# First attention of a two-layer transformer kernel: all five parts of scaling a head pair's last query block made in one go on VectorE

### Which function is being tuned?

```python
def _L0_attn_ref(x, W_DQ, W_UQ, W_QR, W_DKV, W_UK, W_UV, W_KR, W_O):
    c_q = x @ W_DQ
    Qc = heads(c_q @ W_UQ)                 # 64 per head
    Qr = rope(heads(c_q @ W_QR))           # 32 per head
    c_kv = x @ W_DKV
    Kc = heads(c_kv @ W_UK)
    Kr = broadcast(rope(x @ W_KR))
    V = heads(c_kv @ W_UV)
    scores = jnp.einsum('bhqd,bhkd->bhqk', concat(Qc, Qr), concat(Kc, Kr))
    scores = jnp.clip(scores, -80.0, 80.0)
    scores = jnp.where(causal, scores, -jnp.inf)
    weights = jax.nn.softmax(scores / jnp.sqrt(jnp.float32(d_qk)), axis=-1)
    attn = jnp.einsum('bhqk,bhkd->bhqd', weights, V)
    return attn @ W_O

x = x + _layernorm(_L0_attn_ref(_layernorm(x), ...))
x = x + _layernorm(_L0_ffn_ref(_layernorm(x), ...))
x = x + _layernorm(_L1_attn_ref(_layernorm(x), ...))
x = x + _layernorm(_L1_ffn_ref(_layernorm(x), ...))
```

### What was edited?

When VectorE has made the clamp of a pair's third step, the scaling of the last block (`qb == 3`) of the pair before enters the list `todo`. Now the list is emptied there at once: the four reciprocals and the multiplication follow each other, and everything later in VectorE's list (the rotary item after step 2, the clamps of step 3 and later) comes behind them. This happens at the seven boundaries between pairs. No operation is added or left out.

```diff
         clamp(it)
         if todo:
             norm(*todo.pop(0))
         if len(todo) > 3:
             norm(*todo.pop(0))
         if it.e >= LAG0 and steps[it.e - LAG0].last:
             todo += [(steps[it.e - LAG0], part) for part in range(5)]
+            if steps[it.e - LAG0].f["qb"] == 3:
+
+                while todo:
+                    norm(*todo.pop(0))
     todo += [(steps[-1], part) for part in range(5)]
```

### Where does the old version spend its time?

How to read it: one execution, slowest core, us unless ns; L and a number is a source line. 1 busy time by engine, 2 the same in 40 slices (tenths; PEclk the granted TensorE clock), 3 DMA queues, 4 the chain that set the end, 5 groups by cost and what they waited for, 6 DMA issues and landing times.

```text
span 2498.6 us, 37926 instructions; the slowest of 8 cores (2490.2 to 2498.6 us)
## 1 busy us (share of the span) xinstructions
PE 2182.1 (87%) x12075; PEld 849.6 (34%) x12075; DVE 1329.5 (53%) x2164; ACT 1345.3 (54%) x1347; POOL 328.0 (13%) x613
## 2 busy tenths in 40 slices
PE   2678888888799996998499999999988789999994
PEld 1322222222344442443243333333323344444442
DVE  2467676677675235311544665655656677445213
ACT  1247667775466323301308999999986466007402
POOL 2100000001432120000100000000002652121002
PEclk9799999999899999999599999999999999999997
DMA  8120000023066641221301222221250066742223
GB/s 183 30 53 20 16 20 22 16 57 127 18 211 227 214 141 42 77 76 43 51 9 47 64 70 67 66 67 56 71 133 18 28 201 202 239 133 76 81 72 152
DMA packets 134024, 218.41 MB, mean 87 GB/s; under 512 B 28757, under 2 KB 64389, under 8 KB 133834
## 3 DMA queue, kind: packets, MB, share of 16 engines
q1 hardware_dynamic: 98314, 168.27, 22.0%
q0 software_dynamic: 35520, 47.72, 7.9%
HBM read 180.56 MB, written 41.94 MB: 89 GB/s over the span
## 4 chain that ended last, share of the span: by engine, by line
PE 67%; DVE 11%; issue 7%; ACT 7%; POOL 4%; DMA 2%; DVEq 0%; ACTq 0%; POOLq 0%; SPq 0%
PE psA L1085 10%; PE psB L1117 9%; PE psA L1117 9%; PE psB L1492 5%; PE psA L1542 5%; PE psB L1085 4%; PE psB L1554 4%; PE psA L720 4%; PE psB L1558 4%; ACT pbuf L904 3%; PE psB L739 2%; PE psA L1517 2%; DMA w_krsb<-w_krs 2%; PE psB L743 2%; PE psA L709 2%
## 5 line engine op out<-in xcount | busy, mean ns | idle before, releaser
L1746 ACT ACTIVATE pbuf<-psA,negb 128x1024 bf16<-128x1024 f32 x512 | 549.5, 1119 | 122.2 <-PE psA L1542 120.5
L904 ACT ACTIVATE pbuf<-psA,nb 128x1024 bf16<-128x1024 f32 (+1 forms) x320 | 300.9, 985 | 114.5 <-PE psA L720 112.2
L1085 PE MATMUL psA<-xT,wb 128*128 128x512 bf16 x1408 | 321.9, 387 | 32.2 <-DVE hscr L1259 16.8
L1117 PE MATMUL psA<-wb,hbuf 128*128 128x512 bf16 x1024 | 267.1, 381 | 1.1 <-DVE s_ss L1283 1.1
L1117 PE MATMUL psB<-wb,hbuf 128*128 128x512 bf16 x1024 | 266.5, 381 | 0.0
L1554 PE MATMUL psB<-pbuf,v_km 128*64 128x512 bf16 x1024 | 201.4, 387 | 8.5 <-DVE acc L1658 4.1
L1085 PEld LDWEIGHTS psA<-xT,wb 128*128 128x128 bf16 x1408 | 138.8, 99 | 205.7 <-issue 50.0
L1542 PE MATMUL psA<-qpair,kpair 64*128 64x512 bf16 x1024 | 200.8, 387 | 8.4 <-ACT pbuf L1746 3.1
L1558 PE MATMUL psB<-pbuf,ones 128*64 128x512 bf16 x1024 | 198.9, 382 | 0.0
L830 DVE TENSOR_SCALAR pbuf<-pbuf 128x1024 bf16<-128x1024 bf16 (+1 forms) x320 | 118.7, 372 | 109.8 <-ACT pbuf L904 109.6
L720 PE MATMUL psA<-qA,kA 96*128 96x512 bf16 (+1 forms) x320 | 118.1, 369 | 42.6 <-DVE kA L812 20.0
(11 more groups left out here) (221 smaller groups left out, 2931.6 us busy)
## 6 DMA issues: line engine op xcount, KB each, us to landing
wq_scr<-wb POOLq DMA_DIRECT2D x128, 256.0 KB, 4.5
wb<-wq_scr SPq DMA_DIRECT2D x128, 256.0 KB, 2.6
wraw<-w1t SPq DMA_DIRECT2D x32, 512.0 KB, 4.5
wraw<-w2t SPq DMA_DIRECT2D x32, 512.0 KB, 5.0
al_wf<-wupt SPq DMA_DIRECT2D x64, 256.0 KB, 2.8
al_wf<-wdnt SPq DMA_DIRECT2D x64, 256.0 KB, 2.6
wraw<-wupt SPq DMA_DIRECT2D x32, 512.0 KB, 4.5
wraw<-wdnt SPq DMA_DIRECT2D x32, 512.0 KB, 5.0
```

What stands on the lines that cost most here:

```text
L904: e.activation(k.pbuf[it.e % NP0][:].rearrange("p (h c) -> p h c", c=512)[:, :, it.off:512], slot.rearrange("p (h c) -> p h c", c=512)[:, ...
L1085: mm = e.matmul(ff_pair(k, hc)[:, th * 512:(th + 1) * 512], f.wb[(p * 64 + 2 * hg + c // 4) % NW][:, (c % 4) * 256 + hx * 128:(c % 4) * 25 ...
L1117: return e.matmul(ff_bank(k, tt), f.hbuf[:, hc * 1024 + tt * 128:hc * 1024 + (tt + 1) * 128], w[:, (hc % 2) * 512:(hc % 2 + 1) * 512], sta ...
L1746: e.activation(k.pbuf1[n % NP1][:], k.psA[:, (n % 2) * 1024:(n % 2 + 1) * 1024], AF.Exp, scale=1.0, bias=k.negb[j % 2][:]).then_inc(k.s["a ...
```

### How long did it take before?

| | |
|---|---|
| time, median of 3 runs | 2504.19 us (2501.24 to 2613.36) |
| profiled execution: time, span of its slowest core | 2500.2 us, 2498.6 us |
| spans of the 8 cores | 2490.2 to 2498.6 us |
| busy, of the span: TensorE, VectorE, ScalarE | 2182.1, 1329.5, 1345.3 us |
| reciprocals of the scaling, L847 | 128, 116.7 us in all, first and last start at 171.6 and 599.8 us |
| idle of TensorE before products of L739, ended by the scaling's multiplication L851 | 17.5 us, 7 times |

### Did it help?

New time over old: 1.0064, so slower.

The changed kernel took 2518.72 us (median of 4 runs, 2516.59 to 2519.67) against 2502.86 us for the kernel before: a ratio of 1.0064, 95% interval 1.0045 to 1.0084, some 16 us slower. Some executions of every kernel, as the 2613.36 us of the kernel before, fall into a slower state of the chip, and all ratios leave them out.

A forecast was written before the change was run, and what follows sets the result against it. TensorE was taken to set the pace, waiting 17.5 us for VectorE's scaling at seven pair boundaries. 13 us lost at five boundaries and 1 to 2 us possibly gained at another made about 10 us slower: 2514 us, range 2500 to 2527.

The forecast's parts named there:

- The early wait takes the place of the late one: At boundaries with a rotary item, TensorE's idle time before the next scores grows from 1 us to about 5 us.
- 1.6 us later at the second block's first product: At a rotary boundary, the second block's first product starts near 397.3 instead of 395.69, 1.6 us later.
- 1 us more by slower matmuls and VectorE's queue: After the idle, slower matmuls and reciprocals still ahead of the next rotary item cost an estimated 1 us more per boundary.
- Five boundaries at 2.6 us, 13 us: The five boundaries with a rotary item lose 2.6 us each, 13 us in all.
- The other two boundaries: Without an item, the second block's first product lands as before; with an item read by ScalarE, 1 to 2 us gained.
- The other side: The stall at the scores is absorbed as TensorE catches up later; most of 17.5 us stays won, 2490 us.

### Why was the prediction right, and which term was too small?

**Main cause.** The change puts 4.1 us of scaling on VectorE in front of the read-out of the rotary item, a projection for the next pair that sits in a score slot. That read-out frees the score slot that TensorE needs next, so TensorE's wait there grows from 1.0 to 5.1 us at five boundaries; 22.7 us of waits for rotary items were added and 17.5 us of waits for the scaling were removed. The clamps of the second block, three of which VectorE made during the removed wait, and the next block's first two reciprocals now come late as well, just in front of the next rotary item. Shown: with the same burst made behind the rotary item the kernel took 2507.2 us, 1.0017 of the kernel before, against 1.0064 for the change.

**The early wait takes the place of the late one.** Right. The prediction let the scores behind the burst and the read-out start 5.8 us after the later pair's first product (387.89 to 393.7); measured 5.7 us (398.64 to 404.33). The Trainium skill, "TensorE: Matmul & The Clock Gate", section "Architectural detail: the array is 16× 32×32, not 1× 128×128", says that VectorE's queue keeps strict order; the trace agrees: the rotary item's matmuls were done by 398.6, and its read-out began at 402.90, directly behind the burst.

**1.6 us later at the second block's first product.** The mechanism was right, the size was not: that product came 3.4 us later (11.23 us after the pair's first one, against 7.80). The prediction let the stretch from the wait's end to that product take 3.6 us, as before without its wait; it took 5.5 (404.33 to 409.87), at a granted clock of 0.50. With TensorE kept busy through the wait by matmuls whose results nobody uses the clock stayed at 1.00, the stretch took 3.5 us and the product came 1.4 us later, as forecast. The clock was in the prediction only as a part of "1 us more"; that it would stay low for 9 us instead of 3 was not seen.

**1 us more by slower matmuls and VectorE's queue.** The next rotary item was to find VectorE with the following block's reciprocals still before it. It did. In the changed kernel the scores behind that second item came 3.8 us later, only 0.3 more than the product ahead of them, as the lower clock held TensorE back there too; with both waits filled they came 3.06 us later, of which 1.42 were there at that product, so 1.6 us by VectorE's queue. Before, VectorE had made the fourth clamp and the two reciprocals (from 395.79) by 397.6 and stood idle for 1.20 us until TensorE had the second item's matmuls ready (398.75). In the changed kernel these clamps wait for exponentials that begin only after the long wait (ScalarE idle for 6.16 us), and the reciprocals (411.65) stand directly in front of the read-out (413.33).

**Five boundaries at 2.6 us, 13 us.** Measured 15.8 us, 3.2 each (1.9 to 4.6): this term was 2.8 us too small. The prediction's terms, 13 us lost and 1 to 2 won, give 11 to 12 us and not the "about 10" that it went on with; that is 1 to 2 more of the some 6 us between the predicted and the measured loss. The forecast loss was 0.6 of the measured one; the range, 2500 to 2527 us, was wide enough for that.

**The other two boundaries.** At the last, without a rotary item, the second block's first product was to come as before: 0.6 us lost, as its wait only changed from the scaling to the clamp of step 3. At the one whose items ScalarE reads out, a gain of 1 to 2 us was forecast; 0.2 us were lost, another 1 to 2 us of the difference. The gain was there, but did not last. Core 0, kernel before, then after:

```profile
510.24 0.62 PE L739 MATMUL psB<-pbuf,v_km 128*64 128x512 bf16 x2 [2.32 <-DVE attn L851]
...
530.67 0.38 PE L720 MATMUL psA<-qA,kA 96*128 96x512 bf16 x1 [1.08 <-DVE kA L812]
```

```profile
521.18 0.25 PE L739 MATMUL psB<-pbuf,v_km 128*64 128x128 bf16 x2 [1.15 <-DVE pbuf L837]
...
540.86 0.38 PE L720 MATMUL psA<-qA,kA 96*128 96x512 bf16 x1 [2.33 <-DVE kA L812]
```

A wait of 2.32 us for the scaling became one of 1.15 us for the clamp, and from the scores ahead of it to those behind the next wait it took 14.85 us (517.44 to 532.29) instead of 17.55 (504.31 to 521.86). Against these 2.7 us stand 1.2 us lost ahead of them (14.6 instead of 13.4 us from the multiplication of pair 5's third block) and 1.5 us behind a longer wait for a later read-out, 2.33 us instead of 1.08 (15.9 instead of 14.4 us from there to the multiplication of pair 6's third block). With the same order at this boundary, but TensorE kept busy in the waits of the rotary boundaries, the mean over the cores from the one multiplication to the other was 51.5 us (wait for the first rotary item filled) and 52.6 us (both filled), against 54.2 before. What lengthens the later wait was not tested.

**Is it the clock rather than the wait?** No. With TensorE kept busy in the waits for both rotary items the changed kernel had as little time at the lower level (31 us of the stage on one core) as the kernel before kept busy in its wait for the scaling, and took 2514.5 against 2495.5 us, 19 us more. Over the five rotary boundaries the two orders are 17.1 us apart with this help and 15.8 us without. TensorE's waits on one core make up most of that, by an estimate from the rows: five waits for the first rotary item of 5.1 instead of 1.0 us (20.4 us more), five for the scaling of 2.56 us gone (12.8 us less), and five for the second item of 2.2 instead of 0.6 us, as the clock held (7.9 us more), 15.5 us in all. The lower clock costs both orders: filling both waits brought the changed kernel from a ratio of 1.0064 to 1.0037, and filling the kernel before's wait brought that one to 0.9962.

**The other side.** That most of the 17.5 us would stay won because TensorE catches up later did not happen: the losses of the rotary boundaries add up to the end of the stage, 15.8 of the 16.7 us lost there.

### What carries over to other kernels?

When a wait is ended by another engine's queue, moving the awaited work ahead in that queue can remove the wait and bring it back elsewhere; what is overtaken must be looked at, above all read-outs that free a buffer the bottleneck needs next. Here VectorE had about 4 us of scaling, 2 us of rotary read-out and the clamps to make in one stretch, and each order only chose which of them TensorE waited for. The waits on one core for scaling, rotary items and clamps were 17.5, 8.8 and 0.5 us in the kernel before, none, 31.5 and 4.3 us with the scaling first (a ratio of 1.0064), and none, 12.1 and 18.8 us with it behind the read-out (1.0017). The order before, in which the read-out came first and the scaling was spread over the clamps, was the fastest of the three, if only by some 3 us over the last, and a wait in one place that lets another engine catch up may be cheaper than it looks.

### What did the runs show of the hardware?

- The time at the lower clock cannot be read off the wait ahead of it alone: 3 us at a granted clock of 0.51 after a wait of 2.56 us, over 9 us at 0.50 after one of 5.07 us, but some 7 us of 7.6 after one of 2.21 us, where the clock had been held at 1.00 up to that wait. The two levels are the 1.2 and 2.4 GHz of the Trainium skill's "TensorE: Matmul & The Clock Gate", section "What's actually happening"; the low stretches of 0.50 and 0.51 agree with it, and those of 0.55 and 0.89 hold both levels.
- Matmuls whose results nobody uses, put into a wait, held the clock at 1.00. In the kernel before, filling about 2 of 2.5 us of wait at five places made the whole kernel faster, 0.9962 (0.9932 to 0.9993).
- What a stretch at the lower clock costs depends on who sets the pace in it: held at 1.00 up to the second rotary item the changed kernel won 2.0 us there, but 7.6 us at 0.55 followed directly behind it, with TensorE busy throughout, and the kernel as a whole was no faster (1.0072 against 1.0064); with the wait ahead of that stretch filled too it took 1.0037.
